# A graph layer with attention and routing: projection, counts, last keys and the zeroing of the counts rearranged

### What is the reference?

```python
xn = layernorm(x)                                  # x: 1250 x 512
# graph part: 20000 edges plus self loops
deg = segment_sum(ones, dst); dinv = deg ** -0.5
agg = lambda h: segment_sum((dinv[src] * dinv[dst])[:, None] * h[dst], src)
h = agg(relu(batchnorm(agg(xn @ W1 + b1))) @ W2 + b2)
# attention, 8 heads of 64
q, k, v = relu(xn @ WqT + bq), relu(xn @ WkT + bk), xn @ WvT + bv
a = softmax(q @ k.T / (k.sum(-1) + 1e-6)) @ v
x = x + h + a @ WoT + bo
# top-2 router over 64 experts with one shared FFN, capacity 512
t = layernorm(x)
p, idx = top_k(softmax(t @ rwT), 2)
y = gelu(t @ w1T + b1) @ w2T + b2
out = x + y * sum(p where the expert's place < 512)
```

### What was edited?

The zeros are issued by ACT after the second weight, nine transfers without waits between them. The last group of keys is loaded to a buffer of its own and compared inside the first pair of heads. The row sums are spread by matmuls of split fp32r. The projected block is copied out by ACT and added by GpSimd. The counts get five sets of buffers, and VectorE does the first four blocks of counts between the second and the third tile of the normalisation. In the last part the high and low halves of the router's weights are columns of one matmul, and the two bias rows are one matmul of 33 rows.

```diff
-        CL = [[at(f"cl{n}_{r}", 120 + 7.5 * n + 2.5 * r, [P, TP], U16) for r in range(NCOPY)] for n in range(2)]
+        CL = [[at(f"cl{n}_{r}", CL_AT[n][r], [P, TP], U16) for r in range(NCOPY)] for n in range(5)]
+        CL_SET = [0, 1, 2, 3, 4, 0, 1, 2, 0, 1]
-        KEY_QK = [0, 2, 3, 5, 6, 8, 9, 11, 12]
+        KEY_QK = [0, 2, 3, 5, 6, 8, 9, 10, 11]
 # sync
             sp.wait_ge(qk_out[1], 32 * NPAIR)
+            sp.wait_ge(w_lo, 4)
+            sp.dma_start(krow_late[:, :], row_bcast(last_rows)).then_inc(krow_last, 16)
             load_stack(1, 1, 0)
...
             for b in range(NB):
-                if b >= 2:
-                    sp.wait_ge(ct_ready, b - 1)
+                n = CL_SET[b]
+                if n in CL_SET[:b]:
+                    former = max(k for k in range(b) if CL_SET[k] == n)
+                    sp.wait_ge(ct_ready, former + 1)
 # gpsimd: the zero transfers go; after the scatters:
+            gp.wait_ge(xr_b, NB)
+            for b in range(NB):
+                gp.wait_ge(wo_out, b + 1)
+                nc.gpsimd.tensor_tensor(ACC[:, b, :], ACC[:, b, :], WT[:, b % 2, :], ALU.add).then_inc(acc_done, 1)
 # scalar
             weight_high(1)
+            act.wait_ge(zeros_set, 1)
+            for r in range(NCOPY):
+                act.dma_start(c_dram[r][CSIZE:CSIZE + P, :].rearrange("(a p) n -> a (p n)", a=1),
+                              zeros[0:1, 0:P]).then_inc(fill_out[r], 16)
+                rows = c_dram[r][0:CSIZE, :].rearrange("(p c k) a -> p c (k a)", p=P, k=ZW)
+                n = CSIZE // (P * ZW * FILLS)
+                for k in range(FILLS):
+                    act.dma_start(rows[:, k * n:(k + 1) * n, :],
+                                  zeros[:, None, :].to_broadcast([P, n, ZW])).then_inc(fill_out[r], 16)
             x_norm(2)
...
+            def project_out(b):
+                act.wait_ge(wo_ps, b + 1)
+                if b >= 2:
+                    act.wait_ge(acc_done, b - 1)
+                nc.scalar.activation(WT[:, b % 2, :], PS[:, b % 4 + 4, :], ACT.Copy).then_inc(wo_out, 1)
 # vector
+            def compare_last(i): ...   # one column of the last keys, in steps 3 to 10 of the first pair
...
+            counts(*C_PARTS[0])
+            for p in range(NPAIR):
+                normalise(2, p)
+                if p > 0:
+                    normal_low(2, p - 1)
+            normal_low(2, NPAIR - 1)
+            roots(0)
+            counts(*C_PARTS[1])
+            scaled_low(0)
+            roots(1)
+            counts(*C_PARTS[2])
+            scaled_low(1)
             roots(2)
             scaled_low(2)
 # tensor
-                    MM(PS[:, n % 3, 0:w], head_rows[0:H, blk(p)], sums_t[:, c0:c0 + w], start=True, stop=True).then_inc(r_ps, 1)
+                    MM(PS[:, n % 3, 0:w], head_rows[0:H, blk(p)], sums_t[0][:, c0:c0 + w], start=True, stop=False)
+                    MM(PS[:, n % 3, 0:w], head_rows[0:H, blk(p)], sums_t[1][:, c0:c0 + w], start=False,
+                       stop=True).then_inc(r_ps, 1)
...
-                        pe.wait_ge(acc_done, b - 3)
+                        pe.wait_ge(wo_out, b - 3)
...
-            project(0, 2)
+            project(0, 6)
             spread_sums(2)
-            project(2, NB)
+            project(6, NB)
...
-                    pe.wait_ge(acc_done, NB)
+                    pe.wait_ge(wo_out, NB)
...
+                for c in range(KC):
+                    MM(PS[:, bank, c0:c0 + 2 * NE], X2T[0][:, c, blk(b)], RW[:, c, :], start=c == 0, stop=False)
+                for c in range(KC):
+                    last = MM(PS[:, bank, c0:c0 + NE], X2T[1][:, c, blk(b)], RW[:, c, 0:NE], start=False, stop=c == KC - 1)
...
-                for l in range(2):
-                    MM(bank, ones_r[:, :], FB2[l][:, :], start=l == 0, stop=False)
+                MM(bank, ones_r[:, :], FB2[:, :], start=True, stop=False)
```

More of the change, by code:

```diff
@@ L129, in gps_layer @@
         key_eq = at("key_eq", 166, [P, KCOLS, EP], BF16)
+        key_late = at("key_late", 110, [P, KCOLS, EP], BF16)
+        krow_late = at("krow_late", 116, [P, KCOLS * EP], F32)
         krow = [at(f"krow{r}", 168 + 4 * r, [P, KCOLS * EP], F32) for r in range(2)]
@@ L147, in gps_layer @@
         WO_RAW = at("wo_raw", 140, [P, KC, D], F32)
-        head_rows = at("head_rows", 155, [P, D], F32)
-        sums_t = at("sums_t", 80, [H, TP], F32)
+        head_rows = at("head_rows", 155, [P, D], F32R)
+        sums_t = [at("sums_hi", 80, [H, TP], F32R), at("sums_lo", 150, [H, TP], F32R)]
+        WT = at("WT", 140, [P, 2, D], F32)
         bo_all = at("bo_all", 148, [P, D], F32)
@@ L168, in gps_layer @@
         RW_RAW = at("rw_raw", 0, [P, KC, NE], F32)
-        RW = [at("rw_hi", 1, [P, KC, NE], F32R), at("rw_lo", 2, [P, KC, NE], F32R)]
+        RW = at("rw_split", 1, [P, KC, 2 * NE], F32R)
         F1_RAW = at("f1_raw", 3, [P, KC, F], F32)
@@ L173, in gps_layer @@
         F2_RAW = at("f2_raw", 36, [P, FC, D], F32)
-        FB2 = [at("fb2_hi", 36, [1, D], F32R), at("fb2_lo", 38, [1, D], F32R)]
+        FB2 = at("fb2_split", 36, [33, D], F32R)
         F2 = [at("f2_hi", 40, [P, FC, D], F32R), at("f2_lo", 44, [P, FC, D], F32R)]
@@ L178, in gps_layer @@
         X2T = [at("x2t_hi", 55, [P, KC, TP], F32R), at("x2t_lo", 120, [P, KC, TP], F32R)]
-        ones_r = at("ones_r", 79, [1, P], F32R)
+        ones_r = at("ones_r", 79, [33, P], F32R)
         gate = at("gate", 79.5, [P, NB], F32)
@@ L207, in gps_layer @@
         zeros_set = sem("zeros_set")
-        fill_out = [sem(f"fill_out{r}") for r in range(2)]
-        dump_out = sem("dump_out")
+        fill_out = [sem(f"fill_out{r}") for r in range(NCOPY)]
         key_made = sem("key_made")
@@ L214, in gps_layer @@
         krow_in = [sem(f"krow_in{r}") for r in range(2)]
+        krow_last = sem("krow_last")
         key_cmp = sem("key_cmp")
@@ L249, in gps_layer @@
         rt_done = sem("rt_done")
+        rt_low = sem("rt_low")
         o_sum = sem("o_sum")
@@ L260, in gps_layer @@
         wo_ps = sem("wo_ps")
+        wo_out = sem("wo_out")
         acc_done = sem("acc_done")
-        ct_in = [sem(f"ct_in{n}") for n in range(2)]
+        ct_in = [sem(f"ct_in{n}") for n in range(5)]
         ct_sum = sem("ct_sum")
@@ L383, in _ @@
                 sp.dma_start(d[1, blk(pr), :], QL[j % 2][:, :].bitcast(F32)).then_inc(qk_out[j % 2], 16)
-                for n in range(KEY_V + KEY_QK[j] + 2, min(KEY_V + KEY_QK[j + 1] + 2, NKC)):
+                for n in range(KEY_V + KEY_QK[j] + 2, min(KEY_V + KEY_QK[j + 1] + 2, NKC - 1)):
                     load_keys(n)
@@ L394, in _ @@
             sp.wait_ge(qk_out[1], 32 * NPAIR)
+            sp.wait_ge(w_lo, 4)
+            last_rows = key_flat[(NKC - 1) * KCOLS * EP:NKC * KCOLS * EP]
+            sp.dma_start(krow_late[:, :], row_bcast(last_rows)).then_inc(krow_last, 16)
             load_stack(1, 1, 0)
+            sp.wait_ge(s_ready, 1)
             load_stack(1, 1, 1)
+            sp.wait_ge(s_ready, 3)
             load_values(1, 1)
@@ L444, in _, with one @@
             sp.wait_ge(out_done, 16 * NB)
+        def one(ap3):
+            return ap3.rearrange("p a d -> p (a d)")
         @block.gpsimd
@@ L466, in _ @@
                            allow_small_or_imprecise_dtypes=True).then_inc(const_done, 1)
[L468 to L482, removed]
             def scatter(c):
@@ L488, in scatter @@
                 if c < NCOPY:
-                    gp.wait_ge(dump_out, 16 * NCOPY)
-                    for m in range(2):
-                        gp.wait_ge(fill_out[m], 16 * (r + 1) * FILLS // 2)
+                    gp.wait_ge(fill_out[r], 16 * (FILLS + 1))
                 else:
@@ L502, in _ @@
             gp.wait_ge(qk_out[1], 32 * NPAIR)
[L503 to L505 removed]
+            link(nc.gpsimd.memset(head_rows[:, :].bitcast(F32), 1.0))
+            link(nc.gpsimd.affine_select(out=head_rows[:, :], in_=head_rows[:, :].bitcast(F32), compare_op=ALU.is_ge, fill=0.0,
                                          base=0, pattern=[[1, D]], channel_multiplier=-DH))
[L507 removed]
+            nc.gpsimd.affine_select(out=head_rows[:, :], in_=head_rows[:, :].bitcast(F32), compare_op=ALU.is_ge, fill=0.0,
                                     base=DH - 1, pattern=[[-1, D]], channel_multiplier=DH).then_inc(head_rows_done, 1)
@@ L642, in _ @@
             hi_step(NPAIR - 1, 2 * NB - 1)
-            for k in range(NB - 2, NB):
-                out_step(NPAIR - 1, k)
             act.wait_ge(wo_in, 16)
@@ L649, in _, with on_high @@
             act.wait_ge(rt_ps, 1)
-            nc.scalar.activation(sums_t[:, :], ps_flat[0:H, 3 * 512:3 * 512 + TP], ACT.Copy).then_inc(rt_done, 1)
-            act.wait_ge(av_done, NG // 2)
-            for t, (c0, w) in enumerate(TILES):
+            nc.scalar.activation(sums_t[0][:, :], ps_flat[0:H, 0:TP], ACT.Copy).then_inc(rt_done, 1)
+            for k in range(NB - 2, NB):
+                out_step(NPAIR - 1, k)
+            def on_high(t):
```

(125 more changed lines are left out.)

16 lines of the change are left out of this document (7 added, 9 removed).

### What did one profiled run look like?

One profiled execution on the slowest core, in us unless ns is written; L12 is line 12 of the kernel. 1 busy time (PEld: TensorE's weight loads), 2 busy tenths in 40 slices (PEclk: granted clock), 3 DMA queues, 4 the chain that ended last, 5 costly groups with the idle time before them and its releaser, 6 DMA issues.

```text
span 736.9 us, 11056 instructions
## 1 busy us (share of the span) xinstructions
PE 655.3 (89%) x3781; PEld 560.4 (76%) x3781; DVE 523.7 (71%) x1214; ACT 360.2 (49%) x582; POOL 338.0 (46%) x188
## 2 busy tenths in 40 slices
PE   3999799958999999999999997985079989999998
PEld 2777588847999989998998995563067878887874
DVE  6777868637899898889889884546461966456544
ACT  3321344316889889888888894201013233110340
POOL 3137878445888878877878888400000000000000
PEclk9999999967999999999999998797579999999799
DMA  8999789989854554636272111433340000100003
GB/s 310 381 382 244 166 241 321 242 251 201 179 92 61 85 88 59 109 37 108 37 112 32 1 2 2 107 107 108 124 161 1 1 0 12 54 0 1 1 0 140
DMA packets 103212, 83.96 MB, mean 114 GB/s; under 512 B 70349, under 2 KB 81119, under 8 KB 103174
## 3 DMA queue, kind: packets, MB, share of 16 engines
q1 hardware_dynamic: 33826, 72.54, 33.5%
q0 software_dynamic: 68672, 10.23, 12.3%
q10 hardware_dynamic: 676, 0.69, 0.3%
HBM read 54.85 MB, written 28.24 MB: 113 GB/s over the span
## 4 chain that ended last, share of the span: by engine, by line
PE 68%; DVE 17%; DMA 7%; ACT 4%; issue 3%; SPq 1%; DVEq 0%; ACTq 0%
PE PS L1183 14%; PE PS L1258 12%; PE PS L1284 12%; PE PS L1271 11%; PE PS L1427 6%; DMA krow<-key_scratch 4%; PE PS L1361 3%; DMA cl<-count_scratch 3%; PE PS L1397 3%; DVE key_eq L796 2%; PE PS L1475 2%; PE PS L1325 2%; DVE ctr L996 1%; DVE cl L989 1%; PE PS L1472 1%
## 5 line engine op out<-in xcount | busy, mean ns | idle before, releaser
L494 POOL DMA_INDIRECT count_scratch<-key_val,key_idx x160 | 325.5, 2034 | 95.8 <-DMA count_scratch<-key_val,key_idx 51.4
L898 DVE TENSOR_SCALAR_CACHE_REDUCE sn<-PS,negr 128x1250 f32<-128x1250 f32 x80 | 121.4, 1517 | 32.3 <-PE PS L1258 32.2
L1258 PE MATMUL PS<-ks,qs 128*128 128x512 f32 (+1 forms) x480 | 108.8, 363 | 11.2 <-DVE sn L898 11.2
L591 ACT ACTIVATE pr<-sn,negmax 128x1250 f32<-128x1250 f32 x80 | 107.0, 1338 | 17.5 <-DVE sn L898 17.0
L1271 PE MATMUL PS<-ident,pr 128*128 128x128 f32 x800 | 103.7, 276 | 2.1 <-DVE pt1l L906 1.8
L1258 PEld LDWEIGHTS PS<-ks,qs 128*128 128x128 f32 x480 | 81.4, 195 | 23.6 <-DVE sn L898 12.4
L1271 PEld LDWEIGHTS PS<-ident,pr 128*128 128x128 f32 x800 | 90.2, 142 | 8.5 <-DVE pt1l L906 3.7
L1361 PE MATMUL PS<-ctr,hs_hi 128*128 128x512 f32 (+1 forms) x120 | 42.7, 368 | 27.6 <-DVE ACC L968 27.1
L906 DVE TENSOR_TENSOR pt1l<-PS,pt1h 128x512 fp32r<-128x512 f32 x80 | 62.1, 816 | 2.2 <-ACT pt1h L601 2.2
L601 ACT ACTIVATE pt1h<-PS 128x512 fp32r<-128x512 f32 x80 | 55.2, 702 | 17.3 <-PE PS L1271 15.8
L601 ACT ACTIVATE pt0h<-PS 128x512 fp32r<-128x512 f32 x80 | 55.6, 703 | 16.3 <-PE PS L1271 14.5
(11 more groups left out here) (212 smaller groups left out, 1361.2 us busy)
## 6 DMA issues: line engine op xcount, KB each, us to landing
qs<-q_scratch SPq DMA_DIRECT2D x16, 640.0 KB, 6.1
krow<-key_scratch SPq DMA_DIRECT2D x20, 500.0 KB, 5.9
count_scratch<-zeros POOLq DMA_DIRECT2D x6, 1600.0 KB, 12.9
cl<-count_scratch SPq DMA_DIRECT2D x30, 320.0 KB, 3.4
v_scratch<-VV SPq DMA_DIRECT2D x10, 512.0 KB, 7.2
ks<-k_scratch SPq DMA_DIRECT2D x16, 320.0 KB, 7.0
vs<-v_scratch SPq DMA_DIRECT2D x8, 640.0 KB, 4.0
count_scratch<-key_val,key_idx POOLq DMA_INDIRECT x160
```

The lines of the kernel that those rows point to most:

```text
L494: nc.gpsimd.indirect_dma_start(out=c_dram[r], out_offset=bass.IndirectOffsetOnAxis(ap=key_idx[0:EP, c:c + 1], axis=0), in_=key_val[0:EP, c ...
L591: nc.scalar.activation(PR[i % 2][:, 0:T], SN[i % 2][:, :], ACT.Exp, scale=-1.0, bias=negmax[:, i % 2:i % 2 + 1], accum_out=rowsum[:, bass. ...
L898: V.tensor_scalar(SN[i % 2][:, :], ps_flat[:, 0:T], negr[:, bass.ds(g, 1)], None, ALU.mult, ALU.min, accum_out=negmax[:, i % 2:i % 2 + 1]) ...
L1258: last = MM(PS[:, t, 0:w], QS[s][:, part, blk(i % NB)], KS[s][:, c0:c0 + w], start=part == 0, stop=part == 1)
```

### How long did it take before?

| | before |
|---|---|
| median of 3 runs | 737.88 us (733.94 to 741.7) |
| profiled execution, own time | 739.2 us |
| span of the profile | 736.9 us |
| busy: PE, DVE, ACT, POOL | 655.3, 523.7, 360.2, 338.0 us |
| PE busy in 450 to 470 us, granted clock | 17.18 us, 0.61 |
| PE busy in 510 to 530 us, granted clock | 2.12 us, 0.59 |
| DVE waits for the count reads, 440 to 556 us | 28.7 us in 6 waits |
| PE waits for DVE before the first aggregation | 27.1 us |
| zero fills | 6 of 1600 KB, median 12.9 us to landing |
| one vector step of a read block (add, add, sum with degree) | 0.28, 0.74 and 1.42 us |
| logit matmuls 128x64 | 120, each about 0.11 us after the one before |

### What was expected?

Attention was taken as bound by TensorE, with the kernel waiting around it. From 738 us, 36 off for the stage, 5 for matmuls, 2 on for fills gave 699; an earlier last scatter, 1 to 2 us, gave 697, range 684 to 713.

### Did it help?

The kernel now needs 4.8% less time.

The changed kernel takes 702.37 us (median of 4 runs, 700.41 to 704.59) where the kernel before took 737.32 us in the same comparison (733.94 to 741.7): a ratio of 0.952, 95% interval 0.946 to 0.958, or 35 us. The range 684 to 713 held it, and the forecast of 697 us was 5 us too low.

The account below looks back on a forecast made before the run.

Parts of the forecast that it names:

- The stage between attention and aggregation gives 36 us.: From attention to the first aggregation: overlapped count reads, projection off VectorE's adds and a cheaper spread save 36 us.
- the aggregation's start near 495 us: First aggregation: it was to start near 495 us instead of 539.20, its first pass ending about 515 instead of 557.
- the end of the last scatter at 460 to 468: Scatters before the count reads: they end at 460 to 468 us if the zeros land a little earlier.
- The spread of the sums over the heads: After attention's last products: matmuls in reduced fp32 take about half of the 13.67 us of full fp32.
- The fills on ACT's own queue cost 2 us.: Start of the kernel: six fills of 1.6 MB may hold ACT, which normalises x; 2 us lost.
- the risk: Fills hold ACT some 25 us, delaying every scatter, and GpSimd's adds and waits eat most gain: about 747 us; slower 0.02.
- Attention starts 8 us earlier, and that is nearly worthless for the end.: Before attention: comparing the last keys inside attention starts it 8 us earlier, with nearly no gain at the end.
- The last scatter sets the count reads, and so the end.: Before aggregation: count reads can't start before the last scatter, at 469.3 us; scatters, 2.3 us each, set the end.
- Fewer logit and bias matmuls save 5 us.: Last part: 40 fewer logit matmuls at about 0.11 us and ten fewer bias ones save 5 us.
- - 2: End of the sum: a little earlier last scatter takes off another 1 to 2 us.

### Why was the prediction nearly right, and which of its terms were mis-sized?

**The main cause.** The kernel became faster chiefly because the rows of counts are read through five sets of buffers in place of two. With two, a block's read was issued only after an older block's sum, so VectorE stood still for a transfer of about 3.8 us in each of the 7.75 us that a block took. Ahead of the first aggregation these waits came to 23.6 us. Five sets alone, put into the kernel before, brought 22.1 of the 35 us (736.9 to 714.8 us), with no such wait left and the first aggregation at 516.1 instead of 539.2. Taking them out of the changed kernel cost 22.9 us (702.4 to 725.3). Both ways agree, so that is shown.

**"The stage between attention and aggregation gives 36 us."** Too large: the aggregation started 23.0 us earlier by the clock of the run (539.2 to 516.2). The stretch since attention's end shrank by 28.8 us. I had set the aggregation's start near 495 us, 21 us before the 516.2 measured, with the end of the last scatter at 460 to 468; from 539.2 to 495 would be 44 us, and why only 36 went into the sum the prediction doesn't say. The zeros account for 8.6 of the 21: with GpSimd issuing them again the aggregation started at 507.6. The other 12.6 us have two sources. The scatters didn't end earlier even then, at 471.2 against 469.3 in the old kernel, so that part of the term had nothing behind it. And from that end to the aggregation it took 36.5 us where my dates left 27 to 35. The spread of the sums over the heads, which I took at half of 13.67 us, took 10.8 (456.8 to 467.6), as TensorE waits in it for VectorE's normalisation.

**"The fills on ACT's own queue cost 2 us."** This is the step that failed. Issuing is work that the engine's instruction stream waits for. The first two fills were issued in 0.98 us, the last two in 8.71, and ACT, which normalises x, did nothing else for 19.99 us. The Trainium skill describes such an issue for DVE and Sync, in Perfetto Trace Analysis, section DMA Instruction — HWDGE (DVE, Sync): the sequencer is free for its next instruction only after all descriptors of the transfer have been generated. The trace agrees for ACT, which computed nothing during the 19.99 us. In this trace the time of an issue also grows with what was issued before it, from 0.98 to 8.71 us for two equal fills. With the zeros given back to GpSimd the changed kernel took 695.1 us in place of 702.4; with the zeros alone moved to ACT the old kernel took 748.8 us in place of 736.9. So this part of the change costs 7 to 12 us, and without it the whole was 42 us faster (736.9 to 695.1) instead of 35. I named the mechanism as the risk, with 25 us of holding and a slower kernel; the holding was near that (20 us), but only a part of it reached the end: of 15.7 us at the normalisation of x, 10.1 were left at the end of the q and k products.

**"Attention starts 8 us earlier, and that is nearly worthless for the end."** The second half was right. Putting the last keys back before attention moved attention's end by 3.9 us and the time by nothing (702.6 against 702.4 us), because VectorE waits 16.45 us for the first count read anyway. The 8 us were 3.9 by this run, and 5.0 by the one with the zeros given back to GpSimd, in which attention ended at 440.7 instead of 445.7 us: I read the whole wait for the last row as gained, without the group of keys that then had to be compared after the last low halves of k (2.2 us from 160.69). That attention ended 5.8 us later in the changed kernel than before is the zeros' doing.

**"The last scatter sets the count reads, and so the end."** True of the changed kernel (idle 16.45 us until the first read), but not of the kernel before. There the reads were issued at 471.0 us and the first count add came at 480.63, after the third tile's normalisation, for which VectorE first waited 6.79 us on TensorE, and two projection adds. Timeline of VectorE in the kernel before:

```profile
475.92 0.42 DVE L947 TENSOR_TENSOR OP<-PS,OP 128x256 f32<-128x256 f32 x1 [6.79 <-PE PS L1325]
...
480.63 0.28 DVE L988 TENSOR_TENSOR cl<-cl,ident 128x128 uint16<-128x128 uint16 x1
```

The rebuilt projection moved the limit: the first counts stand ahead of the third tile, the adds have left VectorE, and the scatters come out as the last wait. What the rebuilt projection brings was not run by itself. By traces, the old kernel with five sets starts its aggregation at 516.1 us, and the changed kernel with the zeros given back to GpSimd at 507.6; the rebuilt projection and the moved keys together bring those 8.5 us. In the changed kernel the zeros eat them up: 516.2.

**"Fewer logit and bias matmuls save 5 us."** Too small. The part after the second aggregation went from 60.5 to 50.6 us, and the second aggregation, with the first logits in it, from 52.7 to 51.0. With the logits alone put back to twelve short matmuls the changed kernel took 712.3 us. By the traces about 6.3 us of that belong to them, though 40 matmuls at the spacing of 0.113 us would be only 4.5. The rest is TensorE's clock: behind a row of twelve short matmuls for each block the granted clock read 0.70 in a stretch of 5 us, that is, it was for a time at 1.2 GHz instead of 2.4. All four profiles with the short matmuls have this fall, none of the four with four wide and four narrow ones. In the kernel before it read 0.50 from 695 to 700 us; a granted clock of 0.83 from 690 to 710 us and wide matmuls of 0.63 instead of 0.39 us had been there to read. I priced the instructions and not the clock. A part was luck: another fall, behind a wait of 2.5 us of TensorE for VectorE, is in seven of the eight profiles, whatever the logits, and missing in the changed kernel's. With it the last part takes 51.8 to 52.1 us. The remaining 4 us or so, from 60.5 to the 56.4 us of the changed kernel with short logits, go with the bias matmuls and a longer second fall; they were not run apart.

So the sum, 738 - 36 - 5 + 2 - 2 = 697, came near 702 with luck, by errors against each other: the stage (36 us against 23.0) and the zeros (2 against 7 to 12) were too favourable, the last part (5 against 9.9) too modest. The zeros' cost is also part of the stage's miss, so the three don't simply add.

### What carries over to other kernels?

When a read waits for a buffer that is freed only by the work on an older read, look for transfer, add, issue in turn on the chain of waits: with enough buffers the transfer drops out of the chain, as here 23.6 us of waits did, and the gain can be had without touching the rest. Don't issue megabytes in one go from an engine whose next instruction is on the path; an engine that is idle for the next tens of microseconds, as GpSimd was here, can wait for its transfers at no cost. And before paying for an earlier end of one branch, ask which branch the join waits for: here the moved keys moved nothing.

### What did the runs show of the hardware that was not expected?

GpSimd's adds of the projected blocks slow VectorE down. Timelines of the changed kernel, VectorE and GpSimd:

```profile
504.31 0.82 DVE L1028 TENSOR_TENSOR cl<-cl,cl 128x1280 uint16<-128x1280 uint16 x1
...
505.24 1.91 DVE L1028 TENSOR_TENSOR cl<-cl,cl 128x1280 uint16<-128x1280 uint16 x1
```

```profile
505.01 1.46 POOL L514 TENSOR_TENSOR ACC<-ACC,WT 128x512 f32<-128x512 f32 x1 [16.75 <-ACT WT L670]
507.75 1.96 POOL L514 TENSOR_TENSOR ACC<-ACC,WT 128x512 f32<-128x512 f32 x1 [1.28 <-ACT WT L670]
510.68 4.92 POOL L514 TENSOR_TENSOR ACC<-ACC,WT 128x512 f32<-128x512 f32 x2 [0.97 <-ACT WT L670]
```

The same add takes 0.82 us alone and 1.91 us when GpSimd's add has begun 0.23 us before it; that is VectorE waiting for the GpSimd add to end (506.47) and then taking its 0.7 to 0.8 us. In the same way the identity's add took 1.37 instead of 0.28 us and a sum 2.44 instead of 1.48. In the old kernel with five sets, where GpSimd adds nothing, the ten adds lie between 818 and 821 ns. Over these three operations the loss is 1.09 + 1.09 + 0.96 = 3.1 us on the path to the aggregation, and GpSimd's own adds stretch from 1.3 to some 2.5 us. The Trainium skill, SBUF — State Buffer, section SBUF: two separate sides, describes this as a lock on a port pair of the two engines, held for the whole instruction, for a VectorE operation with two SBUF inputs against a GpSimd operation that reads SBUF. The trace agrees with its rows. With the zeros given back to GpSimd the same losses recur: sums of 2.58 and 2.45 us and an identity's add of 1.38. No run took GpSimd's adds away, so what they cost in total stays an estimate from these rows.

The second thing was how the time to issue grows with what is already queued, from 0.98 us for the first two fills of 1.6 MB to 8.71 for the last two, and from 0.25 to 4.65 us for a single row. The third was that a row of 64-column matmuls, in which TensorE was never idle, was followed by a fall of the granted clock in four profiles of four, and the row of four 128-column and four 64-column matmuls in none of four. And the same wait of 2.5 us of TensorE was followed by a fall in seven profiles and not in the eighth.
